# Scaling the second softmax branch: which engine takes the tile of 128 keys

## The chip, the cores and the metric

One Trainium2 chip, 8 cores, one batch row of the input on each; the cores exchange nothing. The time of a run is the device time of the slowest core in microseconds (us), and a kernel's time is the median of its runs. TensorE (PE) multiplies and transposes, VectorE (DVE) and ScalarE (ACT) do the elementwise work, GpSimd (POOL) a small part of it, SyncE (SP) issues most transfers.

## The reference, cut to what matters

Each layer is a differential attention with a residual and a layernorm, followed by a soft mixture of experts with a second residual and layernorm. The part that the change touches is the attention of 16 heads over 512 positions:

```python
A1 = where(causal, Q1 @ K1.T * scaling, -inf)
A2 = where(causal, Q2 @ K2.T * scaling, -inf)
attn = softmax(A1) - lam * softmax(A2)
O = attn @ V
O = O / rms(O) * rms_scale * (1 - LAMBDA_INIT)
```

All is float32. A row of `attn` may be scaled by any factor, because the rms over O takes it out again (the kernel scales its epsilon along with it).

## The kernel before, in words

For each head the scores of both branches are made in five units (`S_UNITS`); a unit fills one PSUM bank. VectorE reduces each unit to a negated row maximum (L994 or L998, step "E"), ScalarE writes the exponentials with their row sums into `prob` (L762, step "E" of its queue). Rows come in four query tiles; by causality query tile 0 has 128 keys, tile 1 has 256, tile 2 has 384 and tile 3 has 512.

The first branch is left as it is. The second branch is multiplied by one weight for each row: VectorE makes a reciprocal (L1008, step "CR") and the weight (L1013, step "CW", which raises `weighed`). Then the four tiles of the second branch are multiplied in place, which is step "CD" on two engines: VectorE takes `DVE_TILES` with a tensor_scalar (L1019) and raises `scaled`; GpSimd takes `POOL_TILES` with a tensor_tensor against the broadcast weight (L869) and raises `scaled_p`. TensorE waits for both before it transposes the head's tiles, both branches accumulated into one bank (L543, steps "T"); ScalarE or VectorE copies the result out (L770 or L1004, steps "TE"), and TensorE multiplies it with V (L564, steps "PV").

The order of every engine's queue comes from one list, `ORDER`, written by hand: five units a head, and steps with due times in units. For a head they are `("CR", 0, 6.4), ("CW", 0, 7.2), ("CD", 0, 9.3), ("T", 0, 10.9), ("T", 1, 11.2)` and so on, so that each engine meets the steps of several heads interleaved. Each engine takes its own steps strictly in that order, whatever is ready. On VectorE two or three reductions of a later head stand between "CW" and "CD"; on GpSimd nothing does.

GpSimd's queue holds more than "CD". Behind every fourth head (3, 7, 11, 15, counted from 0) it makes a small epsilon term (L875, L876). The slot embeddings of the mixture are split into a high and a low half in four pieces: the high half is a copy (L888, step "NH"), the low half a subtraction of two 128x512 tiles in SBUF (L890, step "NL"). "NL" stands directly behind "CD" of heads 7, 9, 11 and 13; "NH" stands behind "CD" of heads 6 and 10 and ahead of "CD" of heads 9 and 13. The inverse rms of a group of four heads (L894, step "MR") follows a wait for VectorE's L1030, and in the second group a scaling of `w_o` (L899) follows that.

When the 80th unit is done, the remaining transposes and products run with TensorE alone setting the pace; then come the output projection, the layernorm and the mixture of experts, each in a fixed order, none of which the change touches.

Of the kernel before, what the change touches and what calls it, by code (L numbers as in the profile page):

```python
# [52 lines left out]

P_COL = {3: 0, 2: 512, 0: 896, 1: 1024}

DVE_TILES, POOL_TILES = (3, 2), (0, 1)

T_UNITS = [[(0, 0)], [(1, 0), (3, 384)], [(2, 0)]]
T_SIZE = [512, 512, 256]
# [1160 lines left out]
```

## Time and profile before

| what | value |
|---|---|
| median of 3 runs | 243.6 us (242.54 to 244.19) |
| the profiled execution's own time | 243.72 us |
| its span on the slowest core (core 0) | 241.8 us |
| spans of the 8 cores | 237.9 to 241.8 us |
| mean granted TensorE clock of the cores | 0.976 to 0.989 |
| busy share of the span: PE, DVE, ACT, POOL | 89%, 76%, 68%, 32% |
| L1019 (VectorE's scaling), 32 instructions | first at 43.4 us, last at 122.0 us |
| L869 (GpSimd's scaling), 32 instructions | first at 41.1 us, last at 121.8 us |

The shares are averages over stages that differ: the attention lasts up to some 137 us, the mixture takes the rest. Durations of one instruction in a queue overlap at their ends, so what an instruction costs its engine is read from the distance between starts.

### The profile page before, as it was taken

Reading aid. Unit: us, or ns where it says so; the run is one execution under the profiler, and the core shown is the slowest. Engines: PE = TensorE matmul, PEld = TensorE weight load, DVE = VectorE, ACT = ScalarE, POOL = GpSimd, SP = SyncE. Lnnn points to the kernel's source line nnn. Section 1 sums busy time; section 2 is a strip of 40 time slices with the busy share of each in tenths; the row PEclk is TensorE's granted clock in tenths of the full one; section 3 lists DMA queues with packets and bytes.
Section 4 is the critical chain, followed back from the end, with each engine's and each line's share of the span. In section 5 each row is a group of like instructions: output and inputs, shape, how many; then the busy total and the mean of one; then the engine's idle time right before and its main releaser. Section 6 shows DMA issues by size and latency. Waiting matters only on the chain.

```text
span 241.8 us, 4442 instructions; the slowest of 8 cores (237.9 to 241.8 us)
## 1 busy us (share of the span) xinstructions
PE 214.4 (89%) x1578; PEld 181.8 (75%) x1578; DVE 183.2 (76%) x400; ACT 165.5 (68%) x462; POOL 76.9 (32%) x98
## 2 busy tenths in 40 slices
PE   0378978989999999999899989998999999999980
PEld 0357456777778877777797777787899999999970
DVE  2027718979999999998853687869688999959464
ACT  0111349989999999898844138839688899999100
POOL 9602001112113639326634290000000069196013
PEclk9997999999999999999999999999999999999996
DMA  6958959959715997000099910000079885000002
GB/s 89 356 177 191 149 139 188 159 187 199 171 64 107 201 393 266 1 3 0 9 329 304 362 46 0 0 3 0 0 255 327 282 314 220 0 0 3 0 0 88
DMA packets 10870, 33.75 MB, mean 140 GB/s; under 512 B 1632, under 2 KB 2656, under 8 KB 8544
## 3 DMA queue, kind: packets, MB, share of 16 engines
q1 hardware_dynamic: 10128, 31.18, 46.7%
q10 hardware_dynamic: 720, 2.29, 2.7%
q8 instruction: 12, 0.20, 0.4%
q14 instruction: 10, 0.08, 0.2%
HBM read 28.75 MB, written 4.72 MB: 138 GB/s over the span
## 4 chain that ended last, share of the span: by engine, by line
PE 57%; DVE 14%; DMA 13%; ACT 5%; issue 5%; POOL 2%; SPq 2%; POOLq 0%; DVEq 0%; ACTq 0%
PE psum L682 12%; DMA qk_scr<-stage 9%; PE psum L543 5%; PE psum L487 5%; DVE neg_max L998 5%; DMA w_qk<-in_w_qk 4%; PE psum L694 3%; PE psum L693 3%; PE psum L695 3%; ACT prob L762 3%; PE psum L600 3%; PE psum L564 2%; PE psum L518 2%; PE psum L375 2%; DVE prob L1019 2%
## 5 line engine op out<-in xcount | busy, mean ns | idle before, releaser
L762 ACT ACTIVATE prob<-psum,neg_max 128x512 f32<-128x512 f32 (+3 forms) x128 | 66.5, 559 | 2.4 <-DVE neg_max L998 2.1
L998 DVE TENSOR_REDUCE neg_max<-psum 128x1 f32<-128x384 f32 (+1 forms) x96 | 44.1, 499 | 6.1 <-PE psum L528 5.4
L543 PE MATMUL psum<-ident,prob 128*128 128x128 f32 x320 | 42.7, 274 | 1.4 <-POOL prob L869 1.4
L518 PE MATMUL psum<-k_stack,q_stack 128*128 128x512 f32 (+3 forms) x128 | 37.3, 370 | 3.7 <-ACT prob L762 2.1
L543 PEld LDWEIGHTS psum<-ident,prob 128*128 128x128 f32 x320 | 35.9, 142 | 3.5 <-issue 3.0
L869 POOL TENSOR_TENSOR prob<-prob,weight 128x128 f32<-128x128 f32 (+1 forms) x32 | 15.9, 519 | 55.8 <-DVE weight L1013 55.5
L682 PE MATMUL psum<-slots_t,w 128*128 128x128 f32 x256 | 30.0, 276 | 0.9 <-ACT slots_t L809 0.9
L762 ACT ACTIVATION_READ_ACCUMULATOR prob<-psum,neg_max 128x1 f32 x128 | 30.6, 239 | 0.0
L682 PEld LDWEIGHTS psum<-slots_t,w 128*128 128x128 f32 x256 | 29.3, 192 | 1.2 <-issue 1.1
L487 PE MATMUL psum<-x_t,w_qk 128*128 128x256 f32 x64 | 20.9, 470 | 9.7 <-DMA w_qk<-in_w_qk 9.7
L518 PEld LDWEIGHTS psum<-k_stack,q_stack 128*128 128x128 f32 x128 | 20.9, 192 | 9.5 <-ACT prob L762 4.4
L487 PEld LDWEIGHTS psum<-x_t,w_qk 128*128 128x128 f32 x64 | 14.5, 244 | 12.0 <-DMA w_qk<-in_w_qk 9.7
L1125 DVE TENSOR_TENSOR w_lo<-w,w_hi 128x1024 fp32r<-128x1024 f32 x16 | 21.5, 1382 | 2.3 <-ACT w_hi L840 2.3
L770 ACT ACTIVATE attn_t<-psum 128x512 f32<-128x512 f32 (+1 forms) x33 | 16.9, 517 | 6.4 <-PE psum L543 6.3
L528 PE MATMUL psum<-mask_b,ident_b 128*128 128x256 bf16 (+1 forms) x80 | 21.0, 262 | 0.0
L840 ACT ACTIVATE w_hi<-w 128x1024 fp32r<-128x1024 f32 x16 | 16.0, 1048 | 4.5 <-PE psum L695 2.6
L693 PE MATMUL psum<-w_hi,h_hi 128*128 128x256 f32 x64 | 18.7, 292 | 0.0
L819 ACT ACTIVATE h_sb<-psum,b_sb 128x128 f32<-128x128 f32 x64 | 18.0, 363 | 0.3 <-PE psum L682 0.2
L695 PE MATMUL psum<-w_hi,h_lo 128*128 128x256 f32 x64 | 18.1, 283 | 0.0
L694 PE MATMUL psum<-w_lo,h_hi 128*128 128x256 f32 x64 | 18.1, 283 | 0.0
L1118 DVE TENSOR_TENSOR h_lo<-h_sb,h_hi 128x512 fp32r<-128x512 f32 x16 | 13.5, 871 | 4.0 <-ACT h_hi L824 4.0
L921 POOL CAST comb_hi<-logits 128x512 fp32r<-128x512 f32 x8 | 7.9, 990 | 26.0 <-ACT logits L828 26.0
(146 smaller groups left out, 452.5 us busy)
## 6 DMA issues: line engine op xcount, KB each, us to landing
w<-in_w SPq DMA_DIRECT2D x16, 1024.0 KB, 9.7
qk_scr<-stage SPq DMA_DIRECT2D x16, 256.0 KB
q_stack<-qk_scr SPq DMA_DIRECT2D x8, 256.0 KB, 5.6
k_stack<-qk_scr SPq DMA_DIRECT2D x8, 256.0 KB, 7.0
slot_raw<-in_slot ACTq DMA_DIRECT2D x1, 1024.0 KB, 12.4
q_stack<-qk_scr SPq DMA_DIRECT2D x8, 128.0 KB, 5.0
k_stack<-qk_scr SPq DMA_DIRECT2D x8, 128.0 KB, 7.6
b_sb<-in_b SPq DMA_DIRECT2D x1, 1024.0 KB, 11.3
```

The source lines that it names most:

```text
L487: last = mm(misc_bank(n)[:, cols], w_qk[:, a, b, c, :], x_t[:, c, cols], start=c == 0, stop=c == DC - 1)
L518: mm(s_bank(n)[:, col:col + KEYS[qt]], q_stack[hg % 2][:, branch, a % GH, P * qt:P * qt + P], k_stack[hg % 2][:, a % GH, 0:KEYS[qt]], star ...
L528: mm(out, ident_b[:], mask_b[:, 0:blocks, :], start=False, stop=True, skip_group_check=True)\
L543: last = mm(t_bank(n)[:, col + P * (qt - j):col + P * (qt - j) + P], prob[a % P_SLOTS][:, branch, P_COL[qt] + P * j:P_COL[qt] + P * j + P] ...
L682: last = mm(h_bank(n)[:, S * q:S * q + S], w1_sb[k][:, c, P * hc:P * hc + P], slots_t[:, c, S * e:S * e + S], start=c == 0, stop=c == DC - 1)
L693: mm(eo_bank(e), hi, w2_hi[e % 2][:, hc, :], start=hc == 0, stop=False)
L694: mm(eo_bank(e), hi, w2_lo[k][:, hc, :], start=False, stop=False)
L695: last = mm(eo_bank(e), lo, w2_hi[e % 2][:, hc, :], start=False, stop=hc == HC - 1)
L762: last = ac(prob[a % P_SLOTS][:, branch, P_COL[qt]:P_COL[qt] + KEYS[qt]], s_bank(n)[:, col:col + KEYS[qt]], ACT.Exp, scale=-1.0, bias=neg_ ...
L819: last = ac(h_sb[e % 2][:, hc, :], h_bank(n)[:, S * q:S * q + S], ACT.Gelu, bias=b1_sb[:, e, hc:hc + 1])
L998: last = v.tensor_reduce(neg_max[:, a, branch, qt:qt + 1], s_bank(n)[:, col:col + KEYS[qt]], AX.X, ALU.min)
L1125: v.tensor_tensor(w2_lo[e % W_SLOTS][:, 4 * k:4 * k + 4, :], w2, w2_hi[e % 2][:, 4 * k:4 * k + 4, :].bitcast(F32), ALU.subtract).then_inc( ...
```

## The change

VectorE multiplies three tiles of each head (512, 384 and 128 keys, in that order), GpSimd the one of 256 keys. The waits, semaphores and places in the order stay as they are.

```diff
-DVE_TILES, POOL_TILES = (3, 2), (0, 1)
+DVE_TILES, POOL_TILES = (3, 2, 0), (1,)
```

The two loops that read these names:

```python
for qt in POOL_TILES:
    p2 = prob[a % P_SLOTS][:, 1, P_COL[qt]:P_COL[qt] + KEYS[qt]]
    last = g.tensor_tensor(p2, p2, weight2[:, a, qt:qt + 1].to_broadcast([P, KEYS[qt]]), ALU.mult)
last.then_inc(scaled_p, 1)
...
for qt in DVE_TILES:
    p2 = prob[a % P_SLOTS][:, 1, P_COL[qt]:P_COL[qt] + KEYS[qt]]
    last = v.tensor_scalar(p2, p2, weight2[:, a, qt:qt + 1], None, ALU.mult)
last.then_inc(scaled, 1)
```

## Rows read from the trace of the kernel before

**Rows 1.** Windows of core 0: stretch, length, each engine's busy us, clock, transfers

```profile
54.90:63.80 8.90, 8.65 (x65) 7.30 (x64) 8.76 (x23) 8.82 (x32) 1.58 (x4) 1.00 0.98 175
63.80:77.00 13.20, 12.85 (x111) 9.70 (x109) 13.13 (x34) 13.12 (x50) 3.48 (x7) 1.00 0.30 95
77.00:89.70 12.70, 12.64 (x117) 10.39 (x116) 12.10 (x33) 12.70 (x47) 4.97 (x8) 1.00 1.05 278
89.70:98.10 8.40, 7.89 (x68) 5.73 (x67) 8.39 (x18) 7.33 (x28) 6.50 (x8) 1.00 0.64 238
98.10:111.80 13.70, 13.63 (x128) 11.03 (x127) 12.93 (x35) 13.26 (x47) 4.84 (x8) 1.00 0.01 2
...
118.40:126.70 8.30, 8.30 (x74) 7.75 (x76) 5.79 (x12) 4.92 (x16) 2.40 (x6) 1.00 0.71 233
```

**Rows 2.** Groups of instructions by form: count, busy us, mean ns, idle before

```profile
L869 POOL TENSOR_TENSOR prob<-prob,weight 128x256 f32<-128x256 f32 x16 | 10.0, 624 | 0.0
...
L1019 DVE TENSOR_SCALAR prob<-prob,weight 128x512 f32<-128x512 f32 x16 | 8.1, 509 | 0.0
...
L1019 DVE TENSOR_SCALAR prob<-prob,weight 128x384 f32<-128x384 f32 x16 | 6.9, 433 | 0.0
...
L869 POOL TENSOR_TENSOR prob<-prob,weight 128x128 f32<-128x128 f32 x16 | 6.6, 414 | 55.8 <-DVE weight L1013 55.5
...
L1013 DVE SCALAR_TENSOR_TENSOR weight<-row_sum,neg_lam,inv_sum 128x4 f32<-128x4 f32 x16 | 4.1, 256 | 0.0
```

**Rows 3.** VectorE's timeline around "CD" of head 11: start, length, instruction

```profile
100.03 0.21 DVE L1013 SCALAR_TENSOR_TENSOR weight<-row_sum,neg_lam,inv_sum 128x4 f32<-128x4 f32 x1
100.16 0.74 DVE L998 TENSOR_REDUCE neg_max<-psum 128x1 f32<-128x384 f32 x2
...
101.42 0.80 DVE L1019 TENSOR_SCALAR prob<-prob,weight 128x512 f32<-128x512 f32 x2
102.14 0.68 DVE L1004 COPY attn_t<-psum 128x512 f32<-128x512 f32 x1
102.74 1.27 DVE L998 TENSOR_REDUCE neg_max<-psum 128x1 f32<-128x512 f32 x2
```

**Rows 4.** GpSimd's timeline behind "CD" of heads 7 and 11

```profile
79.96 1.42 POOL L890 TENSOR_TENSOR sn_lo<-sn_t,sn_hi 128x512 fp32r<-128x512 f32 x1
...
100.38 0.97 POOL L869 TENSOR_TENSOR prob<-prob,weight 128x128 f32<-128x128 f32 x2 [4.01 <-DVE weight L1013]
101.32 0.27 POOL L875 TENSOR_SCALAR eps_sum<-row_sum 128x16 f32<-128x16 f32 x1
101.67 0.31 POOL L876 TENSOR_TENSOR eps_sum<-eps_sum,row_sum 128x16 f32<-128x16 f32 x1
101.94 1.43 POOL L890 TENSOR_TENSOR sn_lo<-sn_t,sn_hi 128x512 fp32r<-128x512 f32 x1
```

**Rows 5.** Timelines of VectorE and GpSimd where SBUF instructions of both overlap

```profile
93.47 1.28 POOL L890 TENSOR_TENSOR sn_lo<-sn_t,sn_hi 128x512 fp32r<-128x512 f32 x1
...
93.92 0.85 DVE L1013 SCALAR_TENSOR_TENSOR weight<-row_sum,neg_lam,inv_sum 128x4 f32<-128x4 f32 x1
...
95.96 1.03 DVE L1019 TENSOR_SCALAR prob<-prob,weight 128x512 f32<-128x512 f32 x2
...
121.39 1.41 DVE L1019 TENSOR_SCALAR prob<-prob,weight 128x512 f32<-128x512 f32 x2
...
121.43 1.15 POOL L869 TENSOR_TENSOR prob<-prob,weight 128x128 f32<-128x128 f32 x2 [2.47 <-DVE weight L1013]
```

**Rows 6.** ScalarE's and VectorE's timelines: first exponentials of heads 8 and 12

```profile
80.99 1.29 DVE L998 TENSOR_REDUCE neg_max<-psum 128x1 f32<-128x512 f32 x2
...
82.07 0.68 ACT L762 ACTIVATE prob<-psum,neg_max 128x512 f32<-128x512 f32 x1
...
103.66 0.73 ACT L762 ACTIVATE prob<-psum,neg_max 128x512 f32<-128x512 f32 x1
```

**Rows 7.** Timelines at the end of the scores: VectorE's L1030, TensorE's transposes

```profile
110.53 0.17 DVE L1030 TENSOR_TENSOR mean_sq<-psum,eps_sum 128x16 f32<-128x16 f32 x1 [0.42 <-PE psum L576]
...
116.93 1.06 PE L543 MATMUL psum<-ident,prob 128*128 128x128 f32 x8 [0.87 <-POOL prob L869]
```

## The prediction

> **What bounds the kernel now.** I read the page's chain first: it runs through the attention on VectorE from about 54 to 64 us and again from 90 to 105, with TensorE and ScalarE between, then through GpSimd's L869 into TensorE. So no single engine bounds this stage. The windows say how close the three are [rows 1]: from 54.9 to 111.8 us VectorE is busy 55.3 of 56.9 us, and ScalarE and TensorE much the same. What VectorE has to spare is 0.14 us in the first window, 0.07 and 0.60 in the next two, nothing from 89.7 to 98.1, and 0.77 in the one after it, mostly at its end, where L1030 waits for TensorE [rows 7]. From 118.4 on TensorE is busy without a gap and the other two are not. GpSimd is idle most of the time in each window, but it shows up in two ways: TensorE waited 0.87 us for L869 at 116.93 [rows 7], and some VectorE instructions are longer while GpSimd works [rows 5].
>
> The other view I rely on is the pair of timelines of VectorE and GpSimd around one "CD" [rows 3, 4]. The reader is to see there how the two queues interlock: GpSimd starts its two tiles 0.35 us after L1013 starts and is through before VectorE comes to its own tiles, 1.39 us after L1013.
>
> **What GpSimd gives up.** Sixteen instructions of 128 keys, 414 ns each, 6.6 us in all [rows 2]. In the queue one is worth less: the pair lasts 0.97 [rows 4] and a tile of 256 by itself 0.62, so everything behind it on GpSimd comes 0.35 us earlier. Most of this ends in idle time, because GpSimd then waits for the next L1013 anyway (55.5 us of such waits) [rows 2].
>
> **What VectorE takes on.** No row shows a 128x128 scaling. The pair of 512 and 384 takes 0.72 us from its start to the next start [rows 3]. L1013, with 4 elements, takes 0.13 us by the same measure (100.03 to 100.16). Two instructions cost 2 x 0.13 = 0.26, which leaves 0.46 us for 896 elements, 0.52 ns each. So 128 elements cost 0.13 + 0.07 = 0.20 us; I use 0.19 to 0.20. The bounds are 0.13 (L1013, almost nothing in it) and 0.36 (half the pair, which is far larger). I take 0.20, since the fit lies between rows of the same kind, and the smallest of them is the nearer one. Sixteen are 3.1 us of VectorE's time.
>
> The Trainium skill (VectorE: DVE Perf Modes, the section on the TRN2 errata) has SBUF to SBUF at 58 + elements/accel cycles of 0.96 GHz, an estimate of 0.127 us for this tile in a twofold mode. By that the sixteen are 2.0 us. For the pair it gives 0.59 where the rows show 0.72, so the rows stand.
>
> **Where these 0.20 us fall.** Heads 0 and 1 ("CD" at 43 to 49 us) are followed by waits for the transfers of the stacks: hidden, and 0.4 us if that cover goes. From head 2 on I follow how late ScalarE becomes, since its exponentials release the banks of TensorE's next scores; the reserve is the time between the end of a reduction and the exponential that reads it. Two reductions last 1.27 and the second starts some 0.60 behind the first (as far as L1004 lies from what follows it), so the first ends about 0.68 after its start: at 80.99 it ends at 81.67 and ScalarE starts at 82.07, a reserve of 0.40; at 102.74 it ends at 103.42 against 103.66, a reserve of 0.24 [rows 3, 6].
>
> - Heads 2 and 3 (to 63.8 us): 0.39 us, with 0.14 to spare and hardly any reserve. About 0.35 us late.
> - Heads 4, 5 and 6: 0.6 us, against 0.07 + half of 0.60 of idle time and a reserve of 0.40. Almost all hidden; 0.4 us late.
>
> **The collision.** While GpSimd's L890 ran from 93.47, L1013, a 0.21 us instruction in its normal row, took 0.85: it waited 0.64 and ran from 94.56, 1.09 us after L890 began [rows 3, 5]. The same happens to L1019: 1.03 in place of 0.80 behind a copy at 95.96, and 1.41 in place of 0.80 at 121.39, where both engines scale head 15 at once; there GpSimd's pair took 1.15 in place of 0.97 as well [rows 3 to 5]. Reductions and copies out of PSUM show nothing of this. So two SBUF instructions of these kinds exclude each other, and the one that is waiting gets in at the other's end. Now see head 11 [rows 3, 4]. Today VectorE's pair starts at 101.42 and L890 is issued at 101.94, during the second tile; it takes 1.43 instead of 1.28, and VectorE has moved on to PSUM and loses nothing. With GpSimd 0.35 us ahead, L890 is issued near 101.55 or a little before, while the first tile of VectorE runs (to about 101.75). It gets in behind that tile, and the second and third tiles wait for its 1.09 us, less about 0.07 that lies between two tiles anyway: 1.02 us lost. Head 7 has the same order and the same L890, 1.42 us at 79.96, so it happens twice. Heads 9 and 13 have "NL" as well, but with "NH" or "MR" ahead of it and no VectorE tile beside it.
>
> The Trainium skill (SBUF — State Buffer, Who interferes with whom) says why: VectorE's two-port modes, and its two-input instructions against GpSimd's reads, share a port pair that the first to issue holds for a whole instruction. It also states that issue order decides who blocks, which is what speaks against this change; held for L890's shown 1.28 us, the two would cost 2.4 us rather than 2.0. The row with L1013 has the release 0.19 earlier.
>
> - Head 7: 0.20 + 1.02, less the rest of the idle time and the reserve. ScalarE goes from 0.4 to 1.2 us late.
> - Heads 8 and 9: 0.39, most of it in idle time at 88 to 90 us. 1.35 us late.
> - Head 10: here the shorter GpSimd helps. L890 at 93.47 ends 0.35 sooner, so L1013 waits that much less, and the 0.23 lost at 95.96 goes; one 0.20 comes back. The part of the gain that VectorE already owes to its own delay is not won twice: net -0.15. 1.2 us late.
> - Head 11: 0.20 + 1.02 less the reserve of 0.24. 2.15 us late.
> - Head 12: 0.20, less a little. 2.3 us late. VectorE's L1030 and GpSimd's "MR" behind it are as late.
> - Head 13: GpSimd's queue (the inverse rms, `w_o`, "NH") runs into L869, for which TensorE waits; that L869 is 0.35 us shorter. 1.95 us late.
> - Heads 14 and 15: VectorE has room, as TensorE sets the pace; 0 (0.3 us if the scaling of head 15 ended as late as TensorE's need of it).
>
> Behind 126 us the rest follows in a fixed order, so 1.95 us stay. The profiled execution took 243.72 us (span 241.8); that makes 245.7 for it. It lies 0.1 above the median of the runs shown, so I forecast 245.6 against 243.6.
>
> **The rivals.**
>
> (a) The collision doesn't come: VectorE's tiles run back to back and L890 gets in behind the last. For it: today's L876, issued during a tile at heads 7 and 11, cost VectorE nothing [rows 3, 4]. Against it: at head 15 both engines were delayed (0.61 and 0.18), which back to back tiles on VectorE would have spared it. Then the ledger is 0.4 late at 90 us, about 0 after head 10, 0.05 after head 12, and -0.3 at TensorE's wait: 243.3, not slower than before. It decides from the point where L890 is issued in a tile.
>
> (b) VectorE sets the pace through all of heads 2 to 12, with no idle time or reserve left to hide anything: 11 x 0.20 + 2 x 1.02 = 4.2, less 0.35 at TensorE's wait and 0.6 at head 10: 3.3, so 246.9. For it: three engines within a few per cent of each other, where a late one pushes the others [rows 1]; against it: the 0.40 and 0.24 of reserve. With a tile at 0.36 it would be 1.8 more; that is the far bound.
>
> (c) TensorE's wait and the GpSimd collisions of today are worth more than I count: 0.87 at 116.93 and 0.64 + 0.23 + 0.61 on VectorE [rows 5, 7], all gone, with nothing late: at most 2.3 us, 241.3. Against it: GpSimd is only 0.35 us shorter at each.
>
> **How the numbers follow.** Forecast 0.50 (244.7 to 246.4), (a) 0.23 (242.7 to 244.3), (b) 0.22 (246.2 to 248.5), (c) 0.05. The range leaves out (c), the lower part of (a) and the upper half of (b): 243.2 to 247.1. About 1% (2.4 us) is what a measurement of this kernel can tell from no change: slower begins at 246.0, which takes 0.10 of the forecast and nearly all of (b), 0.31; faster begins at 241.2 and has 0.03; the rest is 0.66.
>
> **What would show it.** Right: VectorE's L1019 with 48 instructions, a third of about 0.2 us from start to start; "CD" of heads 7 and 11 near 1.9 us where the others take 0.92; L1013 of head 10 with less than 0.5 us of waiting; L1030 about 2.3 us later against head 2, TensorE's transposes of head 13 about 2. Wrong: three tiles of 0.92 at heads 7 and 11, or a lateness that dies out between 80 and 98 us because ScalarE and TensorE have more room than the windows say; or a new wait of TensorE for L1019.

## The result and the profile after

The changed kernel takes 244.68 us (median of 20 runs) beside 242.69 us for the kernel before (20 runs): 1.0065 times as long, 95% interval 1.0043 to 1.0087. The forecast was 2.0 us more, from 243.6 (the median of three runs) to 245.6. The medians of twenty runs lie 1.99 us apart, but 0.9 us lower than forecast, and the ratio gives 1.6 us (1.0 to 2.1), so the agreement to 0.01 us is luck.

To compare the traces I use one mark, the time from VectorE's scaling of head 2 to TensorE's first transpose of head 13, for which it waits for GpSimd. It leaves out the start, where the arrival of transfers differs from core to core. Before, it is 61.99 us (54.94 to 116.93, [rows 7]); after, 64.10 (54.59 to 118.69). From that transpose to VectorE's last instruction it is 121.1 to 121.3 us on every core of both kernels, so the loss of 2.1 us is all made before it. The mark is steady: 61.99 to 62.11 us on the eight cores before, 64.07 to 64.10 after.

Two things lie outside the mark. At the start up to 0.4 us are lost (heads 0 and 1, below). At the end something is won that nobody forecast: behind VectorE's last instruction the kernel takes 3.0 to 3.5 us on the eight cores before, 2.4 to 2.6 after, because the last of the four transfers of the output lands sooner (longest time from issue to landing 2.5 to 3.0 us before, 1.9 to 2.1 after). On the slowest cores, before and after:

```profile
DMA to landing us min/median/max: 1.7/1.8/2.8
...
DMA to landing us min/median/max: 1.7/1.8/1.9
```

On every core before, a packet of the instruction queue q14 runs about 2 us ahead of the end, beside this transfer; after, it runs about 7 us ahead of the end, before the transfers start. The runs below agree on every core: each version with two tiles on VectorE has the packet beside the transfer and 3.0 us or more at the end, each with three has it earlier and mostly 2.4 us. That the packet holds the transfer up is inferred from this; no run moves it alone. Up to 0.4, 2.1 and -0.8 make about 1.7 us, close to the ratio's 1.6.

Windows of the slowest core, the same stretches of work as in [rows 1] (the last is the transposes of the last heads):

```profile
63.50:77.00 13.50, 12.98 (x111) 9.73 (x110) 13.50 (x38) 13.34 (x52) 2.40 (x4) 1.00 0.33 104
77.00:90.70 13.70, 13.13 (x118) 10.64 (x117) 13.18 (x34) 13.03 (x47) 3.95 (x6) 1.00 1.05 270
90.70:99.20 8.50, 8.23 (x72) 6.02 (x70) 8.50 (x23) 7.67 (x29) 5.93 (x6) 1.00 0.57 211
99.20:113.90 14.70, 13.96 (x125) 10.76 (x124) 14.32 (x37) 13.33 (x47) 4.13 (x6) 1.00 0.00 1
120.00:128.50 8.50, 8.50 (x75) 7.74 (x75) 6.42 (x16) 5.44 (x17) 1.76 (x5) 1.00 0.70 239
```

VectorE has nothing left in the first of them (13.50 of 13.50). In the last but one ScalarE has 1.4 us to spare where it had 0.4: it waits for VectorE now. The page's chain, over the whole span, also has more of VectorE: 30% in place of 14%.

The groups by form, as in [rows 2]:

```profile
L869 POOL TENSOR_TENSOR prob<-prob,weight 128x256 f32<-128x256 f32 x16 | 9.8, 613 | 63.6 <-DVE weight L1013 63.4
...
L1019 DVE TENSOR_SCALAR prob<-prob,weight 128x384 f32<-128x384 f32 x16 | 8.7, 541 | 0.0
L1019 DVE TENSOR_SCALAR prob<-prob,weight 128x512 f32<-128x512 f32 x16 | 8.1, 504 | 0.0
...
L1019 DVE TENSOR_SCALAR prob<-prob,weight 128x128 f32<-128x128 f32 x16 | 4.4, 277 | 0.0
```

The tile that changed hands lasts 277 ns. But the tile of 384, which nobody touched, went from 433 to 541 ns on average: 1.7 us in sixteen. VectorE's and then GpSimd's timeline around "CD" of head 11, as in [rows 3] and [rows 4], show where:

```profile
101.09 0.20 DVE L1013 SCALAR_TENSOR_TENSOR weight<-row_sum,neg_lam,inv_sum 128x4 f32<-128x4 f32 x1
...
102.48 2.02 DVE L1019 TENSOR_SCALAR prob<-prob,weight 128x512 f32<-128x512 f32 x3
104.43 0.68 DVE L1004 COPY attn_t<-psum 128x512 f32<-128x512 f32 x1
...
101.44 0.61 POOL L869 TENSOR_TENSOR prob<-prob,weight 128x256 f32<-128x256 f32 x1 [4.33 <-DVE weight L1013]
...
102.56 1.53 POOL L890 TENSOR_TENSOR sn_lo<-sn_t,sn_hi 128x512 fp32r<-128x512 f32 x1
```

L890 is issued 0.08 us after VectorE's first tile starts, waits 0.25 (it lasts 1.53 in place of 1.28) and gets in behind that tile; the second tile waits. From start to start the three tiles take 1.95 us here and 0.92 at other heads, so the collision costs 1.03. Head 7 has the same 1.95 (79.60 to 81.55), and all eight cores have it at these two heads. The only other scaling that waits is head 15's, for GpSimd's tile of the same head, as before (0.48 us, before 0.61). The two exponentials that [rows 6] showed with time in reserve now wait for the reduction (they are the first of heads 9 and 13, not of 8 and 12 as the heading there says):

```profile
82.92 0.69 ACT L762 ACTIVATE prob<-psum,neg_max 128x512 f32<-128x512 f32 x1 [0.67 <-DVE neg_max L998]
...
105.80 0.69 ACT L762 ACTIVATE prob<-psum,neg_max 128x512 f32<-128x512 f32 x1 [0.91 <-DVE neg_max L998]
```

What the shorter GpSimd gave back stands in the last rows: L1013 of head 10 waits no longer (0.85 in [rows 5]), TensorE's wait at head 13 fell from 0.87 to 0.52. L1030 comes 2.46 us later against head 2 than in [rows 7], and its wait is gone. L1013 of head 14 now lasts 1.17, because the last L890 comes ahead of it.

```profile
95.66 0.21 DVE L1013 SCALAR_TENSOR_TENSOR weight<-row_sum,neg_lam,inv_sum 128x4 f32<-128x4 f32 x1
...
112.64 0.17 DVE L1030 TENSOR_TENSOR mean_sq<-psum,eps_sum 128x16 f32<-128x16 f32 x1
...
118.62 1.17 DVE L1013 SCALAR_TENSOR_TENSOR weight<-row_sum,neg_lam,inv_sum 128x4 f32<-128x4 f32 x1
...
118.69 1.06 PE L543 MATMUL psum<-ident,prob 128*128 128x128 f32 x8 [0.52 <-POOL prob L869]
```

How much later each scaling on VectorE starts, counted from that of head 2:

| head | before | after | later |
|---|---|---|---|
| 3 | 4.64 | 4.84 | 0.20 |
| 4 | 10.19 | 10.51 | 0.32 |
| 7 | 24.50 | 25.01 | 0.51 |
| 8 | 29.98 | 31.48 | 1.50 |
| 9 | 35.38 | 36.99 | 1.61 |
| 10 | 41.02 | 42.46 | 1.44 |
| 11 | 46.48 | 47.89 | 1.41 |
| 12 | 51.72 | 54.35 | 2.63 |
| mark (head 13, TensorE) | 61.99 | 64.10 | 2.11 |

Two steps of 1.0 and 1.2 behind heads 7 and 11, and little between them. Added up from start to start on VectorE, the 2.63 us at head 12 are 1.96 for ten third tiles and 2.06 for the collisions, less 0.94 by which VectorE's waits for GpSimd shrank (0.64 at L1013 of head 10, 0.30 at the scaling of heads 6 and 10), less 0.45 in everything else, idle time above all. So about two thirds of what balances the third tiles is waiting for GpSimd that went away, and only the rest is idle time.

### The profile page after: what moved, and what is told of

It reads as the page before. It is cut to its first block, busy times and chain, and to the rows that moved or that the text cites. A ratio compares the mean times of both kernels' runs of the same rounds, so it can differ in the third digit from the quotient of the medians.

```text
span 242.7 us, 4442 instructions; the slowest of 8 cores (239.2 to 242.7 us)
## 1 busy us (share of the span) xinstructions
PE 214.5 (88%) x1578; PEld 180.8 (75%) x1578; DVE 187.7 (77%) x416; ACT 166.5 (69%) x462; POOL 70.9 (29%) x82
## 4 chain that ended last, share of the span: by engine, by line
PE 48%; DVE 30%; DMA 10%; issue 5%; ACT 3%; POOL 2%; SPq 0%; POOLq 0%; DVEq 0%
DVE neg_max L998 12%; PE psum L682 12%; DVE prob L1019 5%; DMA k_stack<-qk_scr 4%; DMA w_qk<-in_w_qk 4%; PE psum L694 3%; PE psum L693 3%; PE psum L695 3%; DVE neg_max L994 3%; PE psum L543 3%; DVE attn_t L1004 3%; DMA qk_scr<-stage 3%; PE psum L600 2%; PE psum L487 2%; ACT prob L762 2%
## 5 line engine op out<-in xcount | busy, mean ns | idle before, releaser
L518 PE MATMUL psum<-k_stack,q_stack 128*128 128x512 f32 (+3 forms) x128 | 38.8, 383 | 5.2 <-DMA k_stack<-qk_scr 3.6
L518 PEld LDWEIGHTS psum<-k_stack,q_stack 128*128 128x128 f32 x128 | 21.9, 200 | 11.9 <-ACT prob L762 4.0
L762 ACT ACTIVATION_READ_ACCUMULATOR prob<-psum,neg_max 128x1 f32 x128 | 28.9, 226 | 0.0
L869 POOL TENSOR_TENSOR prob<-prob,weight 128x256 f32<-128x256 f32 x16 | 9.8, 613 | 63.6 <-DVE weight L1013 63.4
L487 PE MATMUL psum<-x_t,w_qk 128*128 128x256 f32 x64 | 18.1, 419 | 10.2 <-DMA w_qk<-in_w_qk 10.2
L528 PE MATMUL psum<-mask_b,ident_b 128*128 128x256 bf16 (+1 forms) x80 | 21.5, 268 | 0.0
L487 PEld LDWEIGHTS psum<-x_t,w_qk 128*128 128x128 f32 x64 | 12.5, 213 | 11.7 <-DMA w_qk<-in_w_qk 10.2
L1019 DVE TENSOR_SCALAR prob<-prob,weight 128x512 f32<-128x512 f32 (+2 forms) x48 | 18.5, 441 | 0.0
```

What stands on the lines that cost most here:

```text
L487: last = mm(misc_bank(n)[:, cols], w_qk[:, a, b, c, :], x_t[:, c, cols], start=c == 0, stop=c == DC - 1)
L518: mm(s_bank(n)[:, col:col + KEYS[qt]], q_stack[hg % 2][:, branch, a % GH, P * qt:P * qt + P], k_stack[hg % 2][:, a % GH, 0:KEYS[qt]], star ...
L528: mm(out, ident_b[:], mask_b[:, 0:blocks, :], start=False, stop=True, skip_group_check=True)\
L762: last = ac(prob[a % P_SLOTS][:, branch, P_COL[qt]:P_COL[qt] + KEYS[qt]], s_bank(n)[:, col:col + KEYS[qt]], ACT.Exp, scale=-1.0, bias=neg_ ...
L1019: last = v.tensor_scalar(p2, p2, weight2[:, a, qt:qt + 1], None, ALU.mult)
```

## The experiments

My theory was that the two collisions carry the loss and the third tiles are mostly hidden. The rival: the third tiles carry it, because VectorE has no room, and waits at two places are covered. All runs below are against the kernel before on the same chip.

**The changed kernel with L890 held.** Only the two pieces behind heads 7 and 11 wait for VectorE's `scaled`.

```diff
 else:
+    if a in (0, 2):
+        pool.wait_ge(scaled, 8 + 2 * a)
     g.tensor_tensor(lo, whole, hi.bitcast(F32), ALU.subtract).then_inc(sn_split, 1)
```

> The changed kernel, with GpSimd's L890 behind heads 7 and 11 held until VectorE has scaled all three tiles of that head. The mark is the time from VectorE's scaling of head 2 to TensorE's first transpose of head 13: 61.99 us before the change, 64.10 after it. Theory (two collisions of about 1.0 us each carry the loss, the third tiles are mostly hidden): the pair of collisions is gone, scaling takes 0.92 at heads 7 and 11 as elsewhere, the mark is 61.7 to 62.2 and the time within 0.3% of the kernel before. Rival (the third tiles carry it, VectorE has no room): the mark stays at 63.7 to 64.1 and the time 0.6% above.

Ratio 0.9989 (0.9957 to 1.0022). VectorE, GpSimd and TensorE (lines of the mark):

```profile
79.45 1.02 DVE L1021 TENSOR_SCALAR prob<-prob,weight 128x512 f32<-128x512 f32 x3
...
80.55 1.28 POOL L892 TENSOR_TENSOR sn_lo<-sn_t,sn_hi 128x512 fp32r<-128x512 f32 x1 [0.96 <-DVE prob L1021]
...
116.50 1.06 PE L543 MATMUL psum<-ident,prob 128*128 128x128 f32 x8 [0.52 <-POOL prob L869]
```

The mark is 62.04 (from 54.46), within 0.05 us of the kernel before, with all sixteen third tiles in place (62.03 to 62.04 on all eight cores). The rival falls: with the collisions, 2.06 of the 2.11 us go.

**The collision alone.** The kernel before, with the small epsilon term of heads 7 and 11 moved behind L890, so that L890 comes earlier. No third tile.

```diff
-if a % GH == GH - 1:
-    ...
+if a in (GH - 1, H - 1):
+    epsilon(a // GH)
 ...
 g.tensor_tensor(lo, whole, hi.bitcast(F32), ALU.subtract).then_inc(sn_split, 1)
+if a in (0, 2):
+    epsilon(1 + a // 2)
```

> The kernel before (two tiles on each engine), with the small epsilon term of heads 7 and 11 behind L890 rather than ahead of it, so that L890 is issued about 0.7 us earlier and meets VectorE's scaling of these heads. Theory: VectorE's pair takes 1.5 to 1.75 us from start to start at heads 7 and 11 where it takes 0.72 elsewhere; of the 0.85 at head 7 some 0.3 is left after idle time and reserve, of the 1.0 at head 11 some 0.75, so the mark (61.99 before) goes to 62.7 to 63.3 and the time up 0.3 to 0.5%. Rival (third tiles carry the loss, a wait of VectorE at two places is covered): mark within 0.3 us of 61.99, time the same.

Ratio 1.0041 (1.0004 to 1.0078). VectorE at heads 7 and 11, TensorE at head 13:

```profile
79.27 1.65 DVE L1023 TENSOR_SCALAR prob<-prob,weight 128x512 f32<-128x512 f32 x2
...
101.55 1.80 DVE L1023 TENSOR_SCALAR prob<-prob,weight 128x512 f32<-128x512 f32 x2
...
117.86 1.06 PE L543 MATMUL psum<-ident,prob 128*128 128x128 f32 x8 [0.87 <-POOL prob L874]
```

The waits are 0.85 and 1.0 us and the mark is 63.10 (from 54.76): 1.1 of 1.85 us is paid. Moving two tiny instructions on an engine that is idle most of the time makes the kernel 0.4% slower.

**The third tile with GpSimd as long as before.** GpSimd halves 128 keys of the first branch ahead of its own tile, which changes that part of the result.

```diff
+first = prob[a % P_SLOTS][:, 0, P_COL[0]:P_COL[0] + P]
+g.tensor_tensor(first, first, half[:, 0:1].to_broadcast([P, P]), ALU.mult)
 for qt in POOL_TILES:
```

> The changed kernel, with GpSimd kept as long as before: it halves the 128 keys of the first branch in query tile 0 (which changes that part of the result) and then scales its tile of 256, so its later work has the old times and L890 misses VectorE's tiles at heads 7 and 11, except for the last one. Theory: VectorE pays 0.20 us a head, hidden at heads 4 to 8, about 0.35 paid at heads 2 and 3, and 0.2 to 0.5 at heads 9 to 12, with none of GpSimd's relief: mark 62.5 to 63.0, time 0.2 to 0.4% up. If L890 cuts off the last tile at heads 7 and 11, VectorE's scaling shows over 1.8 us there and the mark is above 63.5. Rival (third tiles carry all): scaling of 0.92 at every head and yet a mark of 64 or more.

Ratio 1.0085 (1.0055 to 1.0116), mark 64.97 (from 53.68). The groups by form and TensorE:

```profile
L1021 DVE TENSOR_SCALAR prob<-prob,weight 128x512 f32<-128x512 f32 x16 | 8.4, 523 | 0.0
L1021 DVE TENSOR_SCALAR prob<-prob,weight 128x384 f32<-128x384 f32 x16 | 7.0, 436 | 0.0
L1021 DVE TENSOR_SCALAR prob<-prob,weight 128x128 f32<-128x128 f32 x16 | 6.6, 410 | 0.0
...
118.65 1.06 PE L543 MATMUL psum<-ident,prob 128*128 128x128 f32 x8 [0.87 <-POOL prob L871]
```

My first expectation missed and the second case came: the collision is there again at heads 7 and 11, now at the third tile (410 in place of 277 ns on average, 2.1 us in sixteen). L890 at its old time meets VectorE because VectorE is longer. So the third tile by itself brings the collision too, and this run didn't part the two effects. It is slower than the change itself, as GpSimd's relief is missing and the copy "NH" meets the scaling at heads 6 and 10 again, as in the kernel before (1.18 and 1.14 us in place of 0.92).

**The same with GpSimd held.** Its four pieces behind heads 6, 7, 10 and 11 wait for `scaled`.

```diff
+if a in (0, 2):
+    pool.wait_ge(scaled, 7 + 2 * a + (kind == "NL"))
 part = slice(512 * (a % 2), 512 * (a % 2) + 512)
```

> VectorE takes the third tile, GpSimd works as long as before (it halves the 128 keys of the first branch in query tile 0, which changes that part of the result), and its four pieces behind heads 6, 7, 10 and 11 are held until VectorE has scaled that head: the third tile with neither the collisions nor GpSimd's relief at heads 9 and 13. The mark is again VectorE's scaling of head 2 to TensorE's first transpose of head 13 (before 61.99 us, changed kernel 64.10, with the two L890 held 62.04). Theory: 0.92 at every scaling, some 0.6 us late at head 9, 0.8 at the mark: 62.5 to 63.1, time 0.2 to 0.4% up. Rival (third tiles paid in full): 64 or more.

Ratio 1.0006 (0.9973 to 1.0040). VectorE at head 7, TensorE at head 13:

```profile
78.89 1.00 DVE L1023 TENSOR_SCALAR prob<-prob,weight 128x512 f32<-128x512 f32 x3
...
116.32 1.06 PE L543 MATMUL psum<-ident,prob 128*128 128x128 f32 x8 [0.87 <-POOL prob L871]
```

The mark is 62.46 (from 53.68), just below what I expected: eleven tiles of 0.20 us on the mark's way cost 0.47 us of 2.2. That is less than the tiles alone would cost: from the scaling of head 2 to that of head 12, VectorE's waits for GpSimd are 0.7 us shorter than before, 0.3 of it at the scaling of heads 6 and 10, which the held copies no longer meet. The time was to rise by 0.2 to 0.4%, and no rise is shown; the end of the kernel is 0.8 us shorter here as in the changed kernel. Beside the first experiment (62.04) this run also gives GpSimd's relief at heads 9 to 13: 0.42 us.

**GpSimd shorter alone.** The kernel before without GpSimd's tile of 128 keys, so query tile 0 of the second branch stays unscaled.

```diff
-DVE_TILES, POOL_TILES = (3, 2), (0, 1)
+DVE_TILES, POOL_TILES = (3, 2), (1,)
```

> The kernel before with GpSimd's tile of 128 keys left out (query tile 0 of the second branch stays unscaled, which changes that part of the result) and not given to VectorE: the other half of the change. Theory: L890 comes 0.35 us earlier, gets in behind VectorE's first tile at heads 7 and 11, and the second waits 1.0: the pair takes 1.75 there from start to start, mark 62.1 to 62.8 in spite of the relief at heads 9 and 13, time 0.0 to 0.4% up. Rival (less work can only help): mark 61.3 to 61.7, time down.

Ratio 1.0030 (0.9991 to 1.0069), which does not tell it from no change. VectorE and GpSimd at head 7, TensorE at head 13:

```profile
79.73 1.84 DVE L1019 TENSOR_SCALAR prob<-prob,weight 128x512 f32<-128x512 f32 x2
...
79.68 1.28 POOL L890 TENSOR_TENSOR sn_lo<-sn_t,sn_hi 128x512 fp32r<-128x512 f32 x1
...
117.68 1.06 PE L543 MATMUL psum<-ident,prob 128*128 128x128 f32 x8 [0.52 <-POOL prob L869]
```

Mark 62.51 (from 55.17; 62.36 to 62.49 on the other cores), against 61.3 to 61.7 if less work could only help. Work was taken out and the mark rose, by 0.4 us between the medians of the eight cores (62.41 against 62.03).

**GpSimd's side work moved.** The kernel before, with every half of the slot embeddings behind a head's scaling and held for VectorE's tiles, and `w_o` scaled behind head 14.

```diff
+SIDE_HEADS = (6, 7, 8, 10, 11, 12, 14)
-steps = [(NU * (H // 2 + 2 * n + k) + 3.4, (kind, n, 0)) for n in range(SN_PIECES) for k, kind in enumerate(("NH", "NL"))]
+halves = [(kind, n, 0) for n in range(SN_PIECES) for kind in ("NH", "NL")]
+steps = [(NU * h + 9.4, step) for h, step in zip(SIDE_HEADS, halves)] + [(NU * (H - 2) + 9.5, ("WS", 0, 0))]
 ...
+pool.wait_ge(scaled, (SIDE_HEADS + (H - 1,))[2 * a + (kind == "NL")] + 1)
```

> The kernel before, with GpSimd's splitting of the slot embeddings moved: one half at a time behind the scaling of heads 6, 7, 8, 10, 11, 12, 14 and 15, each held until VectorE has scaled its tiles of that head, and the scaling of w_o moved behind head 14. Theory (VectorE's waits for GpSimd are paid where VectorE sets the pace): L1013 of head 10 and the scaling of head 10 lose their 0.64 and 0.23 us, TensorE its 0.87 us of waiting at head 13: mark 60.3 to 61.2, time 0.3 to 0.7% down. Rival (all this is covered by ScalarE and TensorE): mark within 0.3 us of 61.99.

Ratio 0.9942 (0.9916 to 0.9967). The trace is read up to TensorE's transposes of head 13; from 54 to 118 us the granted clock is 1.00. VectorE at head 10, GpSimd and TensorE at head 13:

```profile
96.91 0.81 DVE L1023 TENSOR_SCALAR prob<-prob,weight 128x512 f32<-128x512 f32 x2
...
114.51 0.97 POOL L872 TENSOR_TENSOR prob<-prob,weight 128x128 f32<-128x128 f32 x2
...
116.67 1.04 PE L546 MATMUL psum<-ident,prob 128*128 128x128 f32 x8
```

No VectorE scaling is above 0.82 us but that of head 15, and TensorE no longer waits for GpSimd. The mark is 60.51 (from 56.16): 1.5 us less, and the time 0.6% less than that of the kernel before, which was itself the faster of the two.

**The same with three tiles on VectorE.** The edit above on the changed kernel.

> The changed kernel with GpSimd's side work moved as in the run before (which had its mark at 60.51 and 0.58% less time than the kernel before). With no collisions left to relieve or to cause, the third tile is only a cost: theory 61.0 to 61.6 and 0.2 to 0.4% above that run, still below the kernel before. Rival (VectorE has room once GpSimd is out of its way): mark 60.3 to 60.7, the same time as that run.

Ratio 0.9942 (0.9910 to 0.9974), mark 61.05 (from 54.02), 0.54 later than with two tiles, as expected. The time was to be 0.2 to 0.4% above that run, and the ratios are the same: behind VectorE's last instruction this version takes 2.4 us on every core, that one 3.0 to 3.5.

```profile
115.07 1.04 PE L546 MATMUL psum<-ident,prob 128*128 128x128 f32 x8
```

**The same with one tile on VectorE.**

```diff
-DVE_TILES, POOL_TILES = (3, 2), (0, 1)
+DVE_TILES, POOL_TILES = (3,), (0, 1, 2)
-("CD", 0, 9.3)
+("CD", 0, 9.45)
...
```

> The other way round, on the kernel with the side work moved: GpSimd scales 128, 256 and 384 keys, VectorE 512 alone and one step later, so that GpSimd is through by then. VectorE gives up 0.33 us a head. If VectorE is what sets the pace there: mark 58.5 to 59.8 and 0.4 to 0.8% below that run. If ScalarE (4.8 us a head) and TensorE hold the same pace: mark 60.0 to 60.6, the same time. If GpSimd's three tiles end too late and meet VectorE's tile: its scaling shows above 0.6 us and the mark rises.

Ratio 0.9962 (0.9935 to 0.9989). VectorE's waits from 54 to 118 us (engine, line, what it waited for, us in total, times, longest), then TensorE at head 15:

```profile
DVE neg_max L998 <- PE psum L531: 2.0, 5, 1.2
...
122.45 1.72 PE L546 MATMUL psum<-ident,prob 128*128 128x128 f32 x14 [0.76 <-POOL prob L872]
```

VectorE now waits for TensorE's scores (0.4 us in all in that window with two tiles), and TensorE waits for GpSimd at head 15. The mark isn't comparable, since its start is the scaling that was moved. The 0.4 to 0.8% below did not come: no gain over the two versions above is shown, and what happens at heads 2 and 3, where its scalings lie 6.10 us apart, was not followed up.

## Why the prediction held, point by point

- **The cost of a tile.** Fitted at 0.20 us from start to start, measured 0.20 (0.92 less 0.72). The estimate of 0.127 us by the formula of the Trainium skill (VectorE: DVE Perf Modes, the section on the TRN2 errata) is below that.
- **Heads 0 and 1.** I had them hidden behind transfers. This step failed on part of the cores. On the three cores of the kernel before where L947, a step of VectorE between the scalings of heads 1 and 2, waited for nothing, it came 10.4 us after the one ahead of head 0's scaling (core 4: 39.98 to 50.37), and on six of the changed kernel 10.8 (core 0: 40.07 to 50.85): there the 0.4 us is paid. I read one core with a wait of 1.14 us and took it for all.
- **Heads 2 to 6.** Forecast 0.35, then 0.4 late; VectorE's scalings are 0.32 late at head 4 and 0.51 at head 7 (the forecast was of ScalarE, whose first exponentials of heads 6 to 8 are 0.42 to 0.43 late).
- **The collision.** Forecast 1.02 us at each of two heads, behind the first tile; measured 1.03 at the tile of 384 at both. The Trainium skill (SBUF — State Buffer, Who interferes with whom) has the pair of ports held for a whole instruction; the trace agrees but for some 0.2 us: L890 takes 1.28 by itself, VectorE lost 1.03, and 0.07 lies between two tiles anyway.
- **What the collisions cost.** Forecast 0.8 and 0.95 of them paid; the steps in the table are 1.0 and 1.2, and 2.06 us in all by the first experiment. ScalarE's first exponentials of heads 9 and 13 are 1.20 and 2.49 late against head 2, forecast 1.2 and 2.15: the lateness behind the second collision was forecast some 0.3 too small.
- **Relief.** Forecast 0.15 at head 10 and 0.35 at head 13; measured 0.17 (1.61 to 1.44) and 0.35 (0.87 to 0.52). In all 0.42 between the two runs that hold L890. The wait of L1013 at head 10, forecast 0.35 shorter, went whole (0.64).
- **The mark.** Forecast 1.95 late, measured 2.11. Rival (a) fell because the collisions came; rival (b) because little of the third tiles was paid (0.47 of 2.2), though waits for GpSimd that went made room for more of them than idle time did; rival (c) because the lateness came: of the waits it counted, VectorE's 0.64 and 0.23 did go, TensorE's 0.87 fell to 0.52 and head 15's 0.61 to 0.48.
- **Behind the mark.** Forecast: the rest follows in a fixed order, so 1.95 us stay. This step failed: the end of the kernel is some 0.8 us shorter. The time came out near the forecast also because this and the 0.4 us at the start, both missed, work against each other.
- **Missed.** I said that no VectorE tile stands beside "NL" of head 13; L1013 of head 14 does, and waited 0.96. It cost nothing visible: TensorE's 20 transposes of head 14 start 3.9 us behind the mark in both kernels.

One thing I did not price: the parts don't add. Without third tiles the collisions cost 0.8 (the run with a shorter GpSimd: 0.4 left over after a relief of 0.42) to 1.1 us; the third tiles without collisions cost 0.47; less 0.42 of relief that makes about 0.85 to 1.15. Together they cost 2.11. The rest, about 1 us, I put down to room on VectorE and ScalarE which either one can use and both can't. The traces show a part of it: what VectorE does beside its scalings and its waits for GpSimd, idle time included, gives up 0.45 us between heads 2 and 12 with the third tiles alone (the first experiment), 0.53 with the collisions alone, and 0.45 with both. What makes up the remainder is not shown.

## What to carry to other kernels

When work leaves an engine, ask what stands behind it in that engine's queue and will now start earlier, and beside which instruction of another engine. Where VectorE's scalings and GpSimd's subtraction, copy or scaling overlapped here, one waited for nearly all that was left of the other. So a semaphore that holds GpSimd's side work until VectorE's tiles are done was worth more in this kernel (2.06 us of the mark) than the balance of the tiles (0.54). Slack that hides one delay is spent: price two delays together. And look at the end of the kernel too: a change in one engine's instruction count went with 0.8 us there.

## What the runs showed of the hardware that I had not expected

A waiting GpSimd instruction gets in between two VectorE tiles that stand back to back, without fail: at heads 7 and 11 on all eight cores. A shift of 0.13 us changes which of the two goes first: with a start 0.05 us ahead of VectorE's (79.68 and 79.73, GpSimd shorter alone) L890 runs its 1.28 us undelayed and VectorE waits; with a start 0.08 behind, it first waits out one tile. Both cost VectorE 1.0 us.

Not every pair of instructions excludes each other. In the kernel before, GpSimd's pow at 88.74 lasted through VectorE's whole scaling of head 9, which took its usual 0.72 us from start to start:

```profile
88.74 2.94 POOL L894 TENSOR_TENSOR inv_rms<-mean_sq,powers 128x16 f32<-128x16 f32 x1 [4.55 <-DVEq L1034]
...
90.32 0.81 DVE L1019 TENSOR_SCALAR prob<-prob,weight 128x512 f32<-128x512 f32 x2
```
